# Two-layer adapter and feed-forward kernel: Sinkhorn rounds in four groups of four token tiles instead of 4, 6 and 6

**Profile.** One profiled execution on the slowest core, in us unless ns is written; L12 is line 12 of the kernel. 1 busy time (PEld: TensorE's weight loads), 2 busy tenths in 40 slices (PEclk: granted clock), 3 DMA queues, 4 the chain that ended last, 5 costly groups with the idle time before them and its releaser, 6 DMA issues. The chain is left out here.

```text
span 754.5 us, 17464 instructions
## 1 busy us (share of the span) xinstructions
PE 601.4 (80%) x5330; PEld 427.2 (57%) x5330; DVE 466.0 (62%) x2319; ACT 292.1 (39%) x675; POOL 148.2 (20%) x197
## 2 busy tenths in 40 slices
PE   0297525660699999999999899999899999699507
PEld 0044222330596796896796796796796896343103
DVE  0563165543112242289489388599598599799997
ACT  0333255451222441431431342431441532599408
POOL 3002445362031041041041041041041041000000
PEclk9999668785799999999999999999999999699858
DMA  9754675775524326326326224326225334511102
GB/s 263 176 191 152 182 242 202 274 276 131 106 66 113 90 59 152 93 58 156 94 64 170 75 64 127 107 59 161 85 63 145 84 99 157 195 43 55 44 1 83
DMA packets 82583, 93.50 MB, mean 124 GB/s; under 512 B 51876, under 2 KB 60196, under 8 KB 82500
## 3 DMA queue, kind: packets, MB, share of 16 engines
q1 hardware_dynamic: 71172, 62.06, 30.7%
q10 hardware_dynamic: 8832, 23.60, 9.1%
q0 software_dynamic: 2496, 6.79, 3.2%
HBM read 74.52 MB, written 17.89 MB: 122 GB/s over the span
## 5 line engine op out<-in xcount | busy, mean ns | idle before, releaser
L870 POOL TENSOR_TENSOR acts<-prod,acts 128x256 f16<-128x256 f32 (+1 forms) x88 | 61.2, 698 | 358.1 <-ACT acts L911 358.0
L1380 PE MATMUL p_y<-wd,acts 128*128 128x512 f16 (+1 forms) x528 | 119.0, 379 | 0.0
L1124 DVE TENSOR_TENSOR hr<-hr,inv 128x48 f32<-128x48 f32 (+1 forms) x588 | 107.6, 223 | 0.0
L1320 PE MATMUL p_gu<-xs,wg 128*128 128x256 f16 (+1 forms) x768 | 96.7, 277 | 6.6 <-issue 5.3
L1123 DVE RECIPROCAL inv<-sums 128x12 f32<-128x12 f32 (+1 forms) x588 | 98.1, 208 | 0.0
L1121 DVE TENSOR_REDUCE sums<-hr 128x12 f32<-128x48 f32 (+1 forms) x588 | 97.3, 205 | 0.6
L1320 PE MATMUL p_gu<-xs,wu 128*128 128x256 f16 (+1 forms) x768 | 95.0, 274 | 0.0
L1215 DVE SCALAR_TENSOR_TENSOR prod<-p_gu,sil 128x256 f32<-128x256 f32 x64 | 27.2, 424 | 102.0 <-ACT sil L956 99.0
L1320 PEld LDWEIGHTS p_gu<-xs,wg 128*128 128x128 f16 (+1 forms) x768 | 74.6, 102 | 17.4 <-issue 9.6
L1380 PEld LDWEIGHTS p_y<-wd,acts 128*128 128x128 f16 (+1 forms) x528 | 50.3, 98 | 55.1
L1461 PE MATMUL p_y<-term,ident 128*128 128x512 f32 x104 | 55.8, 657 | 31.5 <-ACT term L1016 31.0
(11 more groups left out here) (162 smaller groups left out, 885.3 us busy)
## 6 DMA issues: line engine op xcount, KB each, us to landing
bg<-b_tab SPq DMA_DIRECT2D x60, 344.0 KB, 4.6
ad<-a_tab SPq DMA_DIRECT2D x64, 88.0 KB, 2.4
ag<-a_tab SPq DMA_DIRECT2D x70, 64.0 KB, 2.3
xT<-in_xT SPq DMA_DIRECT2D x4, 1024.0 KB, 6.8
bd<-b_tab SPq DMA_DIRECT2D x64, 64.0 KB, 2.3
base_tok<-base_sb SPq DMA_DIRECT2D x14, 256.0 KB, 4.5
s_b<-in_b1t ACTq DMA_DIRECT2D x4, 816.0 KB, 5.7
b_tab<-sb_out ACTq DMA_DIRECT2D x8, 408.0 KB, 6.3
```

Of the source, the lines that this page charges most:

```text
L870: pool.tensor_tensor(acts[0:m, 1, f, :], prod[0:m, (par * FT + f) % 2, :], acts[0:m, 0, f, :], ALU.subtract).then_inc(act_lo, 1)
L1124: yield nc.vector.tensor_tensor(h, h, inv[:, tiles].unsqueeze(3 if rows else 2).broadcast_to(shape), ALU.mult)
L1320: nc.tensor.matmul(slot[0:m, tab, :], w[:, sw, i, f * P:f * P + m], xs1[:, par, sx, i, :], start=(k == 0 and i == 0), stop=(k == 2 and i = ...
L1380: nc.tensor.matmul(p_y[:, t, :], acts[0:m, sx, i, t * P:(t + 1) * P], wd[0:m, sw, i, :], start=(i == 0 and k == 0), stop=False)
```

**Old kernel.**

| what | us |
|---|---|
| median of three runs | 756.05 |
| the profiled execution's own time | 756.14 |
| its span in the profile | 754.5 |
| TensorE busy | 601.4 (80%) |
| VectorE busy | 466.0 (62%) |
| ScalarE busy | 292.1 (39%) |
| window 506 to 563: TensorE / VectorE busy, of 57 | 55.03 / 45.47 |
| window 700 to 755: TensorE / VectorE busy, of 55 | 22.59 / 48.88 |

**Task.**

```python
gate = lora_add(einsum('bnh,fh->bnf', x, W_gate), x, A_gate, B_gate)
up = lora_add(einsum('bnh,fh->bnf', x, W_up), x, A_up, B_up)
act = silu(gate) * up
y = lora_add(einsum('bnf,hf->bnh', act, W_down), act, A_down, B_down)
# then, on y:
x_norm = y * rsqrt(mean(y * y, -1) + RMS_EPS)
H_res_logits = (x_norm @ W_res.T).reshape(B, T, 4, 4) + H_res_base
for _ in range(50):                       # Z = H_res_logits / 0.1
    u = -logsumexp(Z + v[..., None, :], -1)
    v = -logsumexp(Z + u[..., :, None], -2)
H_res = exp(Z + u[..., :, None] + v[..., None, :])
H_res = (1 - g) * I + g * H_res
x_pre = einsum('btnc,btn->btc', streams, H_pre)
x_mixed = einsum('btij,btjc->btic', H_res, streams)
out = x + x_mixed + einsum('btc,btn->btnc', x_pre @ W_branch, H_post)
```

**Change tried.** The 16 tiles are cut into four groups of four. Three of them are normalised within the steps, each within two steps (2 and 3, 4 and 5, 6 and 7) instead of two groups within three steps each. The half rounds after f = 4 to 10 are three instead of two; before the base there are 10 instead of 8, and after td_s 16 instead of 9. The last group has 4 tiles instead of 6, of which ScalarE and TensorE mix two instead of three, and VectorE two instead of three. EARLY follows from GROUPS and becomes 12 instead of 10.

```diff
-GROUPS = ((0, 4), (4, 10), (10, 16))
-CHAIN_STEPS = ((2, 3, 4), (5, 6, 7))
-CHAIN_F = ((1, 0, 1, 0, 2, 2, 2, 2, 2, 2, 2), (1, 0, 1, 0, 2, 2, 2, 2, 2, 2, 2))
-CHAIN_DOWN = ((8, 9), (8, 9))
+GROUPS = ((0, 4), (4, 8), (8, 12), (12, 16))
+CHAIN_STEPS = ((2, 3), (4, 5), (6, 7))
+CHAIN_F = ((1, 0, 1, 0, 3, 3, 3, 3, 3, 3, 3),) * 3
+CHAIN_DOWN = ((10, 16),) * 3
 TAIL_BESIDE = 60
 EARLY = GROUPS[-1][0]
 DIRECT = NT - 2 * T1
-ACT_LATE = 3
+ACT_LATE = 2
```

**Effect.** Slower: a run takes 1.4% more time than it did.

The changed kernel takes 767.93 us (median of four runs, 765.24 to 770.13) against 756.95 us for the kernel before (four runs, 755.43 to 759.08). The ratio is 1.0141 with a 95% interval of 1.0099 to 1.0184: 11 us slower. The profiled executions have spans of 754.5 and 766.5 us, 12.0 us apart.

A forecast was written before the change was run, and what follows sets the result against it. TensorE was taken to bound steps 2 to 7, VectorE close behind, and VectorE the chain after the last step until the last group is normalised. 756 - 12 + 16 + 5 = 765 us; predicted 764, range 753 to 774.

The forecast's parts named there:

- The tail gains 12 us: Behind the last step: 98 half rounds shorter by 0.07 us save 7 us, one tile fewer mixed saves about 5.
- TensorE waits 3 us a step: Steps 2 to 7: td_s comes 4.7 us later, less 1.7 slack; over six steps, first ones a little less, 16 us.
- The 4.7 us: Within a step: td_s later by 3.9 us from feed-forward tiles 4 to 10 and 0.8 before base and td.
- the 1.7 us of slack: Step 5 before the change: td_s done at 526.3 us, TensorE reaches the transposes needing it at 528.0.
- Step 7's end costs 5 us: Behind td_s of step 7: 17 instead of 9 half rounds, 11.7 for 6.8 us, delay the tail's first operations 5 us.
- The rest of the added work: Within the steps: the remaining added half rounds go into VectorE's idle time before the first products; no time added.
- The clock might fall after the waits: After TensorE's waits: the time perhaps exceeds the summed 765 us if the clock falls; no size given.
- The way to the other side: Steps: VectorE regains lateness in waits for ScalarE, TensorE waits under 1 us a step; about 751 us; chance of faster 0.14.

**Why the prediction was right.**

The forecast was 764 us, in a range of 753 to 774, slower as the likeliest; 767.9 was measured, 11 us slower where 8 were expected. The main cause is the work that VectorE gets within the steps: 49 half rounds a step instead of 33. It makes TensorE wait 13.7 us in six places for the adapter correction of the down projection (td_s), stretches the six steps from 337.6 to 352.0 us, and holds up the tail's first operations by 5.4 us; the smaller last group gives back 11. With the rounds in the steps thinned to the old 33 and all else as changed, the kernel took 743.5 us, 24 us less.

The terms one by one:

- The tail gains 12 us, it was said: 7 by shorter half rounds, 5 by one tile fewer behind them. In the traces it is 7.2 and 3.8, 11.0 in all. The 1.2 us that are missing in the second term are TensorE's: the eight matmuls of the first late tile took 6.44 us instead of 5.34, at a mean granted clock of 0.57 instead of 0.69, and so the last copy had to wait 2.17 us for TensorE where it had waited 0.75.
- TensorE waits 3 us a step for the adapter correction of the down projection, 16 us over six steps. The direction and the place were right: 1.40, 3.11, 1.40, 2.40, 2.09 and 3.34 us, together 13.7, and the six steps became 14.4 us longer. The term was sized 1.6 us too high against this trace. That waits and lengthening are so near each other is chance: TensorE had 5.5 us of other gaps in these steps before, which the new waits swallowed, and it now needs 4.3 us more for the same matmuls at a lower granted clock. With a third of the rounds left out the steps take 334.7 us, 17.3 less than in the changed kernel and 3.0 less than before, since in the kernel before one step had a wait of 1.2 us for a transfer of adapter weights and another a slower clock behind a gap of 2.3 us.
- How the 16 us were counted holds less well than their size. The 4.7 us by which the correction comes later and the 1.7 us of slack were both read for step 5 and used for all six. In steps 2 to 4 the kernel before normalises its group of four tiles, whose half rounds already took 0.69 us, so nine more in front of the correction are 6.2 us, not 4.7. And the slack in steps 2 to 7 was 2.9, 2.9, 2.4, 1.7, 1.7 and 0.6 us. Here steps 3 and 7 of the kernel before, from VectorE's last operation on the correction (L1246, done 0.73 us after its start) to TensorE's transposes of it (L1411):

```profile
410.11 0.73 DVE L1246 TENSOR_TENSOR td_s<-td_f,td_s 128x128 f16<-128x128 f32 x2 [0.83 <-ACT td_s L982]
...
413.74 0.39 PE L1411 MATMUL p_at<-ident,td_s 128*128 128x128 f16 x4
...
638.80 0.73 DVE L1246 TENSOR_TENSOR td_s<-td_f,td_s 128x128 f16<-128x128 f32 x2 [0.83 <-ACT td_s L982]
...
640.15 0.39 PE L1411 MATMUL p_at<-ident,td_s 128*128 128x128 f16 x4
```

  The same count with these numbers gives 3.3, 3.3, 3.8, 3.0, 3.0 and 4.1 us, 20.5 together: the two oversights nearly cancel in each of the first steps, and the waits measured don't follow the count step by step. The nearness of 16 to 14.4 is in part luck.
- Step 7's end costs 5 us: 5.4 in the trace, and with nine half rounds fewer there the kernel took 761.5 us, 6.5 less (4.3 of it at this place in the profiled executions, where the clock fell behind the wait and y itself came later). What the first tail operation reads was ready 7 us before VectorE came to it.
- The rest of the added work goes into idle time before the products: VectorE's waits for ScalarE there fell from 61.2 to 21.2 us, so 40 us of the added rounds did cost nothing.
- The clock might fall after the waits. It did, behind a wait of 3.11 us and one of 2.40, but not behind one of 3.34. In the steps it had nearly no effect, because VectorE set their length (below).

The sum of the terms by the traces is 14.4 + 5.4 - 11.0 = 8.8 us, the forecast's 9. The span has 3.2 us more that arise before step 2; another kernel with four groups and the same dense schedule has them not, so they are not the change's. The medians' 11 us, with an interval of 7.5 to 13.9 (0.0099 and 0.0184 of 757), hold 8.8.

One step of the reasoning was weaker than its number. The wait was counted at one point, as rounds that stand in front of the correction less its slack of 1.7 us. By that count, moving ten half rounds a step behind the correction should have saved some 8 us. It cost 5.5 (773.4 us): the waits for the correction went in the four steps, but 10.9 us of waits for products came, and VectorE idled 4.5 us waiting for TensorE's adapter product, which the rounds had covered. VectorE is all but full: the last five of the six steps took 58.6 to 59.4 us each, whether TensorE was busy for 55.4 or 58.0 of them. So the wait only moves, and the place of the rounds decides besides how much of VectorE's other waits they cover. The old groups of 4, 6 and 6 tiles with only the dense schedule of the change, each group done in two steps and the third left nearly empty, took 775.3 us: it is the work in one step against that step's idle time, and not the total, which this left as it was.

The way to the other side that was named, VectorE regaining each step's lateness in its waits for ScalarE, fell: those waits were used up (5.3 us over the last four steps, and 24.5 us of idle time of every kind in their 236.5).

Taken together, the exchange was a bad one. Taking two tiles out of the last group saved 98 x 0.07 us and a tile; it cost a whole further group of 98 half rounds in the steps, since a half round of four tiles (0.69 us) is hardly cheaper than one of six (0.76), and the groups before took no more half rounds for being larger. The Trainium skill says in "VectorE: DVE Perf Modes", section on the TRN2 errata, that VectorE operations on SBUF operands pay a fixed extra cost for each instruction, so that many small tiles pay it again and again. The trace agrees: a third fewer elements save 9% of a half round.

**What to carry to other kernels.**

Before moving work of a second engine under a busy first one, set the amount per stage against the idle time of that stage, less the waits inside dependent chains that the order of the work leaves unfilled; where the sum is near the stage's length, the first engine waits, wherever the work is put. Cutting small dependent VectorE operations into more groups multiplies their number and hardly shortens each: compare the count times the time of one, in both forms. Work in front of an operation can cover that operation's own wait, so moving it behind may cost more than it frees. A slack read in one stage holds for that stage: here it went from 2.9 to 0.6 us over six steps. And a wait that the profile names is where the full engine is met; what it costs shows in the length of the stage.

**What the runs showed of the hardware that was not expected.**

Behind the wait of 3.11 us in step 3 of the changed kernel TensorE ran at its lower level, 1.2 instead of 2.4 GHz, for the rest of the down projection: the granted clock from 421.24 to 425.40 us was 0.50. The timeline, after, of step 3:

```profile
421.24 0.61 PE L1411 MATMUL p_at<-ident,td_s 128*128 128x128 f16 x4 [3.11 <-DVE td_s L1246]
421.64 4.05 PE L1380 MATMUL p_y<-wd,acts 128*128 128x512 f16 x9
...
425.48 1.85 PE L1419 MATMUL p_y<-bd,td_t 128*128 128x512 f16 x4
```

of step 5, behind a wait of 2.40 us (granted clock 0.55 from 539.43 to 543.10):

```profile
539.43 3.71 PE L1380 MATMUL p_y<-wd,acts 128*128 128x512 f16 x9
```

and of step 7, behind a wait of 3.34 us (granted clock 1.00 from 657.94 to 660.90):

```profile
657.71 0.40 PE L1411 MATMUL p_at<-ident,td_s 128*128 128x128 f16 x4 [3.34 <-DVE td_s L1246]
657.94 2.11 PE L1380 MATMUL p_y<-wd,acts 128*128 128x512 f16 x9
```

Nine equal matmuls took 4.05 us in step 3 and 2.11 in step 7, behind nearly equal waits, and 3.71 in step 5 behind a shorter one. In the kernel with nine half rounds fewer behind step 7 the wait in step 7 was 3.38 us and the nine matmuls took 3.30. Waits of 1.40 and 2.09 us left them at 2.11. The Trainium skill ("TensorE: Matmul & The Clock Gate", Part 1) describes a default throttled state that activity releases; the trace agrees in that the slower pace follows idleness, and shows that it does not follow each time. The 2 us that it cost in step 3 were not added to the kernel: the step to the next transposes took 59.4 us, as the others do (58.6 to 59.3), because VectorE set the pace and TensorE's next wait was only 1.40 us. Where VectorE has room, they are added: in the kernel with the old groups and the dense schedule, waits of 3.14 and 4.96 us were each followed by a step with hardly any rounds, in which TensorE was busy without a gap for 57.7 us, where the kernel before took 55.07 for its step 7.
